# Four-layer graph network on one core: the first chunk's row maxima taken key chunk by key chunk while the next keys are made, and the keys of all heads from one matmul, spread by transfers

**Profile.** How to read it: one execution, slowest core, us unless ns; L and a number is a source line. 1 busy time by engine, 2 the same in 40 slices (tenths; PEclk the granted TensorE clock), 3 DMA queues, 4 the chain that set the end, 5 groups by cost and what they waited for, 6 DMA issues and landing times. The chain is left out here.

```text
span 3126.0 us, 41892 instructions
## 1 busy us (share of the span) xinstructions
PE 2957.2 (95%) x13414; PEld 1823.8 (58%) x13536; DVE 2453.2 (78%) x3700; ACT 1738.5 (56%) x1877; POOL 1450.8 (46%) x823
## 2 busy tenths in 40 slices
PE   7999999999999998989988889999999999999997
PEld 6788777787787776668876434333433333333432
DVE  6888887888888977788888987786868687777821
ACT  5676666666665665657654214544444444544464
POOL 4445544555564434345544105444444445454564
PEclk9999999999999999999999769999999999999998
DMA  9999999999988786779984233233323324232220
GB/s 358 354 348 342 335 342 326 342 341 339 346 331 308 282 302 243 253 276 359 355 293 170 74 109 120 99 109 108 112 96 105 115 82 139 82 126 94 80 76 24
DMA packets 134505, 679.72 MB, mean 217 GB/s; under 512 B 13088, under 2 KB 18592, under 8 KB 68768
## 3 DMA queue, kind: packets, MB, share of 16 engines
q1 hardware_dynamic: 132640, 675.33, 60.1%
q10 hardware_dynamic: 1664, 1.72, 0.2%
HBM read 674.90 MB, written 2.10 MB: 217 GB/s over the span
## 5 line engine op out<-in xcount | busy, mean ns | idle before, releaser
L550 DVE TENSOR_TENSOR adj_lo<-raw,adj_hi 128x2048 fp32r<-128x2048 f32 x512 | 1201.2, 2367 | 237.6 <-ACT adj_hi L370 233.4
L370 ACT ACTIVATE adj_hi<-raw 128x2048 fp32r<-128x2048 f32 x512 | 978.3, 1916 | 479.7 <-DMA raw<-adj_t_dram 307.3
L882 POOL TENSOR_TENSOR E<-E 128x1024 f32<-128x1024 f32 x256 | 603.5, 2377 | 743.0 <-DVE mask_q L1148 628.3
L949 ACT ACTIVATE E<-psum 128x512 f32<-128x512 f32 x1024 | 577.1, 596 | 579.5 <-PE psum L1045 520.3
L1170 DVE CUSTOM_DVE_ANT_0 masked<-psum,mask_q 128x512 bf16<-128x512 f32 x1024 | 658.2, 687 | 158.0 <-PE psum L1010 157.3
L450 PE MATMUL psum<-adj_hi,x_hi 128*128 128x512 f32 x2048 | 587.5, 409 | 37.3 <-POOL x_lo L333 20.6
L457 PE MATMUL psum<-adj_lo,x_hi 128*128 128x512 f32 x2048 | 557.5, 394 | 16.3 <-DVE adj_lo L550 16.0
L1045 PE MATMUL psum<-QB,K 98*128 98x512 f32 x1024 | 561.8, 584 | 2.1 <-ACT E L949 2.1
L453 PE MATMUL psum<-adj_hi,x_lo 128*128 128x512 f32 x2048 | 557.4, 395 | 2.6 <-issue 2.6
L450 PEld LDWEIGHTS psum<-adj_hi,x_hi 128*128 128x128 f32 x2048 | 387.8, 192 | 146.4 <-issue 38.0
L457 PEld LDWEIGHTS psum<-adj_lo,x_hi 128*128 128x128 f32 x2048 | 387.0, 190 | 107.1 <-DVE adj_lo L550 25.9
(11 more groups left out here) (139 smaller groups left out, 1818.7 us busy)
## 6 DMA issues: line engine op xcount, KB each, us to landing
raw<-adj_t_dram SPq DMA_DIRECT2D x448, 1024.0 KB, 7.0
raw<-adj_dram SPq DMA_DIRECT2D x64, 1024.0 KB, 6.9
raw_q<-adj_dram SPq DMA_DIRECT2D x128, 512.0 KB, 4.7
raw_t<-adj_t_dram SPq DMA_DIRECT2D x128, 512.0 KB, 3.7
out_dram<-y SPq DMA_DIRECT2D x8, 256.0 KB, 2.5
w_sb<-weights_dram ACTq DMA_DIRECT2D x1, 960.0 KB, 9.1
X<-x_dram SPq DMA_DIRECT2D x1, 256.0 KB, 3.0
rows<-bias_rows_dram ACTq DMA_DIRECT2D x3, 64.0 KB, 11.2
```

Source lines behind the costliest of these rows:

```text
L370: act.activation(adj_hi[:, slot, :], raw[:, slot, :], ACT.Copy, **sums)\
L550: nc.vector.tensor_tensor(adj_lo[:, slot, :], raw[:, slot, :], adj_hi[:, slot, :].bitcast(F32), ALU.subtract)\
L882: pool.tensor_tensor(E[:, q % 2, part_], E[:, q % 2, part_], E[:, 2 + q % 2, part_], ALU.add)\
L949: act.activation(E[:, exp_slot(t), h * CHUNK:(h + 1) * CHUNK], bank(h % 2), ACT.Exp)\
```

**Timings so far.**

- time, median of 3 runs: 3127.83 us (3127.15 to 3133.25)
- profiled execution: 3127.81 us, span 3126.0 us
- granted TensorE clock, mean of the span: 0.967
- PE (TensorE matmul) busy: 2957.2 us (95%)
- DVE (VectorE) busy: 2453.2 us (78%)
- ACT (ScalarE) busy: 1738.5 us (56%)
- POOL (GpSimd) busy: 1450.8 us (46%)
- chain that ended last: PE, issue, DVE: 33%, 5%, 5%

**Computes.**

```python
x = layernorm(x + mlp_rounds(x, adj, ...))      # 3 rounds, 5 distinct adj @ x products survive
x = layernorm(x + gru(adj @ x, x))
x = layernorm(x + (adj/deg) @ x @ W_in + (adj.T/deg) @ x @ W_out)
# fourth layer: n = 4096, H = 4 heads, C = 32
q, k, v = (x @ W + b).reshape(n, H, C)           # one W, b for each of q, k, v
attn = einsum('nhc,mhc->hnm', q, k) / sqrt(C)
neg = where(adj == 0, -inf, attn)
m = max(neg, axis=-1)
e = where(adj == 0, 0, exp(neg - m))
out = einsum('hnm,mhc->hnc', e / sum(e), v)
x_r = x @ Ws + bs
beta = sigmoid(concat([out, x_r, out - x_r]) @ Wb)
x = layernorm(x + beta * x_r + (1 - beta) * out)
```

**Change tried.** The keys of all heads come from one matmul per chunk (128 output partitions, head h in rows 32h to 32h + 31). ScalarE writes the rounded part and VectorE the rest into two pieces of `E`, which is free at that time, and SyncE's queue issues 12 transfers of 32 x 512 per chunk that put them where `K` has them: 8 of the rounded part, 4 of the rest. The first query chunk's queries are made before the keys of chunk 1. The 128 scores go key chunk by key chunk, 16 in each; between the scores of one chunk stand the transposes, the key matmul and the value matmuls of the next, before scores 0, 4 and 10. The masks of the first four query tiles are made in the same order, two of 128 x 1024 per key chunk, from loads of two row tiles x 512 columns, where before they were made tile by tile. The main loop is unchanged.

```diff
+        def first_order():
...
+            steps = [("x",), ("key", 0)] + [("query", h) for h in range(HEADS)] + [("xr",), ("value", 0)]
+            for kc in range(KC):
+                scores = [(t, h) for t in range(QT) for h in range(HEADS)]
+                for u, (t, h) in enumerate(scores):
+                    if kc + 1 < KC and u in TURN_KEY_VALUE:
+                        steps.append((("turned", "key", "value")[TURN_KEY_VALUE.index(u)], kc + 1))
+                    steps.append(("first", t, h, kc))
+                    if kc == KC - 1 and t > 0 and h == 1:
+                        steps.append(("maximum", t - 1))
+            return steps + [("maximum", QT - 1)]
...
+        def key_parts(kc):
+
+            return E[:, 2 + kc % 2, 0:CHUNK], E[:, 2 + kc % 2, CHUNK:2 * CHUNK]
...
-                for tile in range(QT + 1):
-                    for quarter in range(4):
-                        load_q(tile, quarter)
+                def load_first(kc, pair):
+
+                    at_least(sp, mask_q_ready, 2 * kc + pair - 1)
+                    src = adj.rearrange("(t p) n -> p t n", p=P)[:, 2 * pair:2 * pair + 2,
+                                                                 kc * CHUNK:(kc + 1) * CHUNK]
+                    sp.dma_start(raw_q[:, pair, :].rearrange("p (t n) -> p t n", t=2), src)\
+                        .then_inc(raw_q_in[pair], 16)
...
+                def spread_keys(kc):
+
+                    hi, lo = key_parts(kc)
+                    where = slice(kc * CHUNK, (kc + 1) * CHUNK)
+                    sp.wait_ge(keys_hi, kc + 1)
+                    for row in (0, 64):
+                        for h in range(HEADS):
+                            sp.dma_start(K[row:row + C, h, where].bitcast(F32), hi[h * C:(h + 1) * C, :])\
+                                .then_inc(K_in[kc % 2], 16)
+                    sp.wait_ge(keys_split, kc + 1)
+                    for h in range(HEADS):
+                        sp.dma_start(K[32:32 + C, h, where].bitcast(F32), lo[h * C:(h + 1) * C, :])\
+                            .then_inc(K_in[kc % 2], 16)
+
+                for pair in range(2):
+                    load_first(0, pair)
+                for kc in range(KC):
+                    spread_keys(kc)
+                    for pair in range(2):
+                        if kc + 1 < KC:
+                            load_first(kc + 1, pair)
+                for quarter in range(4):
...
-                def keys(c):
-                    act.wait_ge(xc_turned, c + 1)
-                    at_least(act, values_done, c)
+                def turned(kc):
+                    act.wait_ge(xc_turned, kc)
+                    act.wait_ge(values_done, kc)
                     act.activation(xt[:, :], bank(0), ACT.Copy).then_inc(xct_ready, 1)
-                    where = slice(c * CHUNK, (c + 1) * CHUNK)
...
+                def key_hi(kc):
+                    act.wait_ge(keys_done, kc + 1)
+                    at_least(act, K_in[kc % 2], 16 * COPIES * (kc // 2))
+                    act.activation(key_parts(kc)[0].bitcast(F32R), bank(1), ACT.Identity, bias=bk_sb[:, 0:1])\
+                        .then_inc(keys_hi, 1)
...
+                key_hi(0)
                 for h in range(HEADS):
                     query(0, 1 + h, h)
+                for kc in range(1, KC):
+                    turned(kc)
+                    key_hi(kc)
...
-                def keys(c):
-                    pe.wait_ge(xc_ready, c + 1)
+                def turned(kc):
+                    pe.wait_ge(xc_ready, kc + 1)
+                    at_least(pe, xct_ready, kc - 1)
                     for t in range(QT):
                         mm = nc.tensor.transpose(bank(0)[:, t * P:(t + 1) * P], xc[:, t, :], ident[:, :])
                     mm.then_inc(xc_turned, 1)
-                    pe.wait_ge(xct_ready, c + 1)
-                    for h in range(HEADS):
-                        at_least(pe, keys_split, HEADS * (c - 1) + h + 1)
-                        nc.tensor.matmul(bank(1 + h)[0:96, :], wk_sb[:, h, :], xt[:, :],
-                                         start=True, stop=True).then_inc(keys_done, 1)
-                    at_least(pe, values_ready, c)
+
+                def key(kc):
+                    if kc == 0:
+                        pe.wait_ge(side_read, 1)
+                    else:
+                        pe.wait_ge(xct_ready, kc)
+                        pe.wait_ge(keys_split, kc)
+                    nc.tensor.matmul(bank(1), wk_sb[:, :], xt[:, :], start=True, stop=True).then_inc(keys_done, 1)
+
+                def value(kc):
+                    at_least(pe, values_ready, kc)
                     for t in range(QT):
-                        mm = nc.tensor.matmul(bank(5)[:, t * D:(t + 1) * D], xt[:, t * P:(t + 1) * P],
+                        mm = nc.tensor.matmul(bank(2)[:, t * D:(t + 1) * D], xt[:, t * P:(t + 1) * P],
                                               wv_sb[:, :], start=True, stop=True)
                     mm.then_inc(values_done, 1)
...
+                    if kind == "first":
+                        _, t, h, kc = item
+                        if t == 0 and h == 0:
+                            pe.wait_ge(K_in[kc % 2], 16 * COPIES * (kc // 2 + 1))
+                            pe.wait_ge(side_read, 2 + HEADS)
                         mm = nc.tensor.matmul(dst, QA[0:96, h, t * P:(t + 1) * P],
                                               K[0:96, h, kc * CHUNK:(kc + 1) * CHUNK], start=True, stop=True)
...
-                pe.wait_ge(keys_split, HEADS * NC)
+                j = 0
+                for step in first_order():
+                    if step[0] in ("turned", "key", "value"):
+                        (turned, key, value)[("turned", "key", "value").index(step[0])](step[1])
+                    else:
+                        j = sides([step], -1, 0, j)
...
-                def keys(c):
-                    where, tiles_ = slice(c * CHUNK, (c + 1) * CHUNK), slice(QT * c, QT * (c + 1))
...
+                def key_lo(kc):
+                    hi, lo = key_parts(kc)
+                    dve.wait_ge(keys_hi, kc + 1)
+                    at_least(dve, K_in[kc % 2], 16 * COPIES * (kc // 2))
+                    nc.vector.scalar_tensor_tensor(lo.bitcast(F32R), bank(1), bk_sb[:, 0:1], hi,
+                                                   op0=ALU.add, op1=ALU.subtract).then_inc(keys_split, 1)
...
+                def first_mask(kc, pair):
+                    dve.wait_ge(raw_q_in[pair], 16 * (kc + 1))
+                    at = (kc % 2) * QT * CHUNK + pair * 2 * CHUNK
+                    nc.vector.tensor_scalar(mask_q[:, 1, at:at + 2 * CHUNK], raw_q[:, pair, :], 0.0, -BIG,
+                                            ALU.is_equal, ALU.mult).then_inc(mask_q_ready, 1)
...
+                    if kind == "first":
+                        _, t, h, kc = item
+                        dve.wait_ge(mask_q_ready, 2 * kc + t // 2 + 1)
+                        at_least(dve, side_read, number - 3)
+                        at = ((kc % 2) * QT + t) * CHUNK
+                        nc.vector.tensor_tensor_reduce(
+                            out=masked[:, j % 4, :], in0=src, in1=mask_q[:, 1, at:at + CHUNK], scale=1.0,
+                            scalar=FLOOR, op0=ALU.add, op1=ALU.max, accum_out=first_maxima[:, t, h, kc:kc + 1])\
+                            .then_inc(side_read, 1)
+                        if kc + 1 < KC and (t, h) in ((1, 1), (2, 1)):
+                            first_mask(kc + 1, t - 1)
+                        if kc == KC - 1 and h == 0:
+                            make_mask_q(QT, t)
+                        if kc == KC - 1 and h == HEADS - 1:
+                            row_maxima(number, first_maxima[:, t, :, :])
                     if kind == "maximum":
                         t = item[1]
...
-                layer2_norm(0, 0)
-                for c in range(NC):
-                    keys(c)
-                    if c < 3:
-                        layer2_norm(*((0, 1), (1, 0), (1, 1))[c])
-                    if c >= NC - 4:
-                        make_mask_q(0, c - (NC - 4))
-                prep = [item for items in side_order(True, False) for item in items]
                 dve.wait_ge(setup_pool, 7)
-                sides(prep, -1, 0, 0)
+                j = 0
+                for step in first_order():
+                    if step[0] == "key":
+                        if step[1] == 0:
+                            layer2_norm(0, 0)
+                        key_lo(step[1])
+                        if step[1] == 0:
+                            layer2_norm(0, 1)
+                            first_mask(0, 0)
+                            first_mask(0, 1)
+                    elif step[0] == "value":
+                        value(step[1])
+                        if step[1] == 0:
+                            layer2_norm(1, 0)
+                    elif step[0] != "turned":
```

(90 more changed lines are left out.)

**Predicted.** VectorE was taken to bound the changed stretch: about 17 us of splits plus the idle 7.4 us make about 24 us, less 5 us of new waits, net about 20 us: 3107 us, between 3096 and 3120, chance 0.91 for faster.

**Outcome.** Faster: a run takes 0.73% less time than it did.

The changed kernel takes 3107.68 us (median of 4 runs, 3102.47 to 3108.83) against 3128.52 us before: ratio 0.9927, 95% interval 0.991 to 0.9945, about 21 us faster. The profiled execution took 3107.27 us, with a span of 3105.5 us.

A forecast was written before the change was run, and what follows sets the result against it.

The forecast's parts named there:

- VectorE bounds the stretch, and its work there counts in full: 1770 to 1844 us: VectorE busy 73.27 of 74 us; key stretch before: 50.58 of 58; all saved time on the path.
- 24 splits fewer, 17 us: Key stretch: 32 key splits on 32 partitions, 22.6 us, become 8 on 128 at 0.7 us each, saving about 17 us.
- The masks stay as they are: Score stretch: VectorE's masks, like the 128 maxima and value additions, were to stay, with no gain counted.
- The 7.4 us that VectorE idles in the key stretch come back, and new waits cost about 5 us: 1686 to 1744 us: 7.4 us idle should largely go; new waits and TensorE's work cost 5 us over seven chunks.
- The transfers have some 8 us to land and hide: Each key chunk: the transfers of the keys have some 8 us to land, so they hide.
- A wait at the split at half clock, up to 1 us per chunk: VectorE's key split between scores 3 and 4: half-clock key matmul, ScalarE's copy and handovers leave up to 1 us wait.
- TensorE at half clock and late transfers could hold each chunk by 3.5 us or more: Strongest counter-case, seven chunks: the holds eat the 24 us, ending about 3130 us; no own chance, slower 0.04.

**Why the prediction was right.**

**Main cause.** The 21 us (3128.52 to 3107.68 us) come from VectorE's work in the stretch between the third layer and the main loop of the fourth. That stretch was bound by VectorE (busy 147.75 of 160.05 us) and is now 140.47 us with 126.90 us of work. The work fell by 20.9 us and the idle time stayed (12.3 to 13.6 us). Of the 20.9 us, 16.6 are the key splits, 8 on 128 partitions in place of 32 on 32, and 3.3 are masks.

**Both halves are needed for it.** With the scores interleaved but the keys made as before, VectorE kept 145.57 us of work, the stretch took 157.85 us and the kernel 3128.03 us, no change. With one key matmul, one split and the transfers, but all keys before the first score, VectorE had 17 us less work and the kernel was 6.4 us slower (3135.15 us), because SyncE's queue needs 7.5 us to issue a chunk's twelve transfers, 60 us for eight chunks, and nothing covers them. Interleaving gains nothing by itself; it hides the transfers that the cheaper splits need.

**Step by step.**

- *VectorE bounds the stretch, and its work there counts in full*: right, see above.
- *24 splits fewer, 17 us*: 16.6 us (22.6 to 6.0; 738 ns each before on 32 partitions, 750 ns after on 128). With the same 512 elements in every partition, four times the partitions cost nothing.
- *The masks stay as they are*: 3.3 us too little credit. Two masks of the kernel before had started 0.01 and 0.06 us after a memset of GpSimd and taken 2.34 and 2.29 us, where one takes 0.69; they ended 0.55 us after the memset of 1.80 us. After the change all take 0.69 us. By the Trainium skill (SBUF — State Buffer, "SBUF: two separate sides") VectorE in a two-port mode and GpSimd take a shared port pair as an exclusive lock, and the loser blocks for a whole instruction; the traces agree, though none shows the mode of the masks. That the masks now miss the memsets is luck of the order, not part of the design; with either half of the change alone, too, no mask took more than 0.70 us.
- *The 7.4 us that VectorE idles in the key stretch come back, and new waits cost about 5 us*: net 2.4 us of gain forecast, 1.3 us of loss measured. The new waits were mis-sized: 6.5 us at the splits, and 7.1 us at the beginning and end of the stretch, where about 5 had stood beside the 7.4. This error of 3.7 us and the missing 3.3 us of the masks nearly cancel, and so the stretch came out at 19.6 us less; that the total then met 3107 to the microsecond is luck, since stretches that nobody changed moved by 3 and 4 us.
- *The transfers have some 8 us to land and hide*: this step left out the price of the issues, and they hide only just. From ScalarE's copy of the keys the twelve issues and the landing take 8.9 us (the last issue starts 6.9 us after the first, plus 2.0 us), and with the four scores, the key matmul and the copy that come first the loop is 13.4 us, as long as the period of 13.5 us. The price is the number of issues, at 0.62 us each. The Trainium skill (DMA: Bandwidth & Descriptors, "Issuing engines are not separate DMA queues") says that issuing from several engines saves only sequencer time, "which is usually small relative to the DMA itself". Here it isn't small: a chunk's twelve transfers take 7.5 us to issue, and the last lands 2.0 us after its own issue starts; the measurement decides.
- *A wait at the split at half clock, up to 1 us per chunk*: 0.87 to 1.18 us, right in size. The key matmul took 1.91 us, its time at half clock, in all six chunks that waited; where it took 1.24 us, in one chunk of a variant with four transfers on ScalarE's queue, the wait was 0.25 us. But it is one of two holds of equal length. With the split alone moved four scores later the stretch stayed at 140.35 us (140.76 for the changed kernel beside it); with four of the twelve transfers alone moved to ScalarE's queue it was 137.40 us; with the split two scores later and four transfers on ScalarE's queue, and the mask loads still issued last, it was 135.21 us and the kernel took 3096.22 us.
- *TensorE at half clock and late transfers could hold each chunk by 3.5 us or more* (the way to 3130 us): they held it by 1.2 us, a period of 13.5 us against 12.35 us of VectorE's work. The clock did not stay at a half: it averaged 0.71 from 1730 to 1810 us, and the value matmuls, forecast at 2.1 us, took 1.05 us in four of the seven chunks and 1.5 to 1.9 us in the others. It was 0.50 where the key matmul ran, and there it counted.

**What stays open.** The first three layers and the main loop, whose code did not change, differ between profiled executions. The main loop was 1278.3 us before, 1272.5 to 1275.3 us in the changed kernel and in every other variant, and 1286.5 us with interleaving alone. So the total of one execution is good to a few us only, and the sums above go by the stretch. Why the loop differs was not tried. About 1 us of the 20.9 us of VectorE's work was not followed up.

**What to carry to other kernels.**

Where VectorE bounds a stretch, lay out its operation so that all 128 partitions work, and let transfers put the parts where they belong; but count the transfers' issues on their queue as work, and put them beside work of the bounding engine, or the gain comes back as waiting. Overlap is worth only the bounding engine's idle time that it really removes: look in the trace after for where that time went, and when one wait moves without getting shorter, look for a second loop of the same length before giving it up. Before moving transfers to a second queue, see what large loads will then run beside them: with the loads issued meanwhile, a transfer landed after 4.5 us and not 2.0.

**What the runs showed of the hardware.**

- One transfer of 64 KB from SBUF to SBUF takes 2.0 us to land and holds its queue for about 0.6 us, on SyncE's and ScalarE's queue alike (0.59 and 0.61 us). Twelve of them are bound by the issue and not by the bytes.
- The last of four such transfers, issued on ScalarE's queue beside two 512 KB loads of SyncE's, took 4.5 us to land (4.1 to 4.5 us in all chunks from 1735 us on). On one queue with the loads issued behind all twelve the longest were 2.4 to 2.5 us. Where one such load was issued just ahead of them on the same queue, the first took 3.3 to 3.5 us.
- A VectorE mask of 128 x 1024 from SBUF that starts together with a memset of GpSimd (1.80 us) takes 2.3 us, not 0.69.
- With key, value and transposing matmuls between the scores, the clock granted to TensorE averaged 0.69 over the stretch, as before the change (0.68: 0.91 while keys were made, 0.50 while scores alone were). In the chunks it went up and down between the two levels: a key matmul took 1.91 us at 0.50 and 1.24 us where the clock averaged 0.66 around it.
- A VectorE operation that reads 512 elements per partition from PSUM took 738 ns on 32 partitions and 750 ns on 128.
